# Three GRU graph layers: four second-layer states turned by VectorE and DRAM, the last layer later in the order, x added by GpSimd

### What is the reference?

```python
def _gru_cell(inp, h, w_ih, w_hh, b_ih, b_hh):
    gi = inp @ w_ih.T + b_ih
    gh = h @ w_hh.T + b_hh
    i_r, i_z, i_n = jnp.split(gi, 3, axis=-1)
    h_r, h_z, h_n = jnp.split(gh, 3, axis=-1)
    r = jax.nn.sigmoid(i_r + h_r)
    z = jax.nn.sigmoid(i_z + h_z)
    n = jnp.tanh(i_n + r * h_n)
    return (1.0 - z) * n + z * h
A = (adj != 0).astype(x.dtype)
h = jnp.maximum(_layernorm(x, axis=-1), 0.0)
for i in range(3):
    m = jnp.einsum('bnd,de->bne', h, weight[i])
    aggr = jnp.einsum('bst,bsd->btd', A, m)
    h = _gru_cell(aggr, h, w_ih, w_hh, b_ih, b_hh)
return x + h
```

### Which lines change?

Four things change. The order is that of before up to group 8; from there on the last layer runs four groups behind the first one instead of three, and near the end the item (3, 12) stands between (2, 14) and (2, 15). Of the second-layer states, those of groups 5, 7, 9 and 11 go by VectorE's block turns and DRAM, as most of the first layer's do, instead of by TensorE's turns and ScalarE's copies. In the last layer ScalarE multiplies the turned x by `H_SCALE` in place, GpSimd adds it to the kept part (VectorE did the addition, with the scale in the same instruction), and VectorE's last operation takes the scale out again. GpSimd's addition stands right behind the kept part, ahead of the low part of the state before it.

```diff
@@ -34,9 +34,13 @@
 
 
 
+
+FAR = 8
 ORDER = ([(1, 0), (1, 1), (1, 2), (2, 0), (1, 3), (2, 1), (3, 0)]
-         + [i for g in range(4, GROUPS) for i in ((1, g), (2, g - 2), (3, g - 3))]
-         + [(2, GROUPS - 2), (2, GROUPS - 1)] + [(3, g) for g in range(GROUPS - 3, GROUPS)])
+         + [i for g in range(4, FAR) for i in ((1, g), (2, g - 2), (3, g - 3))]
+         + [(1, FAR), (2, FAR - 2)]
+         + [i for g in range(FAR + 1, GROUPS) for i in ((1, g), (2, g - 2), (3, g - 4))]
+         + [(2, GROUPS - 2), (3, GROUPS - 4), (2, GROUPS - 1)] + [(3, g) for g in range(GROUPS - 3, GROUPS)])
 ITEMS = len(ORDER)
 AT = {item: n for n, item in enumerate(ORDER)}
 
@@ -45,7 +49,8 @@
 
 TURNED_FIRST = range(5)
 BOUNCED_FIRST = [g for g in range(GROUPS) if g not in TURNED_FIRST]
-BOUNCED_STATES = [(1, g) for g in range(2, GROUPS - 1)]
+BOUNCED_STATES = [i for i in ORDER if i[0] < LAYERS and i[1] < GROUPS - 1 and AT[i[0] + 1, i[1]] - AT[i] > 5
+                  and (i[0] == 1 or i[1] % 2 == 1)]
 TURNED_STATES = [i for i in ORDER if i[0] < LAYERS and i not in BOUNCED_STATES]
 
 
@@ -191,6 +196,7 @@
         s_r, s_z, s_rn, s_tanh = sem("s_r"), sem("s_z"), sem("s_rn"), sem("s_tanh")
         s_fresh, s_kept, s_state, s_with_x = sem("s_fresh"), sem("s_kept"), sem("s_state"), sem("s_with_x")
         s_hi, s_lo, s_flip = sem("s_hi"), sem("s_lo"), sem("s_flip")
+        s_scaled_x = sem("s_scaled_x")
         s_turn, s_nodes, s_nodes_act = sem("s_turn"), sem("s_nodes"), sem("s_nodes_act")
 
         block = ctx.enter_context(nc.Block())
@@ -539,6 +545,11 @@
                 act.wait_ge(s_agg, n + 1)
                 act.activation(u16[:, n % 2, 0, :], ps_u[:, :], ACT.Copy, scale=U_SCALE).then_inc(s_uhi, 1)
 
+            def scaled_x(g):
+                act.wait_ge(s_xt[g % SLOTS], (g // SLOTS + 1) * 16)
+                t = x_turned[:, g % SLOTS, :]
+                act.activation(t, t, ACT.Copy, scale=H_SCALE).then_inc(s_scaled_x, 1)
+
             def state_hi(it):
                 layer, g = it
                 act.wait_ge(s_state, AT[it] + 1)
@@ -565,6 +576,8 @@
                     weights_hi(NN)
                 if b2 is not None and b2[0] < LAYERS:
                     state_hi(b2)
+                if it is not None and it[0] == LAYERS:
+                    scaled_x(it[1])
                 for g in at_step(NORM_B, m):
                     if NORM_A[g] < m:
                         normalise(g, (2, 3))
@@ -722,17 +735,8 @@
                 else:
                     dve.wait_ge(s_with_x, g + 1)
                     wait_before(dve, s_store[g % SLOTS], g // SLOTS * 16)
-                    dve.tensor_tensor(result[:, g % SLOTS, :], kept[:, n % 2, :], ps_n[n % 2][:, :],
-                                      ALU.subtract).then_inc(s_state, 1)
-
-            def with_x(it):
-
-                _, g = it
-                t = kept[:, AT[it] % 2, :]
-                dve.wait_ge(s_kept, AT[it] + 1)
-                dve.wait_ge(s_xt[g % SLOTS], (g // SLOTS + 1) * 16)
-                dve.scalar_tensor_tensor(out=t, in0=t, scalar=1.0 / H_SCALE, in1=x_turned[:, g % SLOTS, :],
-                                         op0=ALU.mult, op1=ALU.add).then_inc(s_with_x, 1)
+                    dve.scalar_tensor_tensor(out=result[:, g % SLOTS, :], in0=kept[:, n % 2, :], scalar=1.0 / H_SCALE,
+                                             in1=ps_n[n % 2][:, :], op0=ALU.mult, op1=ALU.subtract).then_inc(s_state, 1)
 
             def turned_nodes(it):
                 layer, g = it
@@ -782,8 +786,6 @@
                     if what not in SOON and what not in BY_SCALAR:
                         turned_nodes(what)
                 if b1 is not None:
-                    if b1[0] == LAYERS:
-                        with_x(b1)
                     fresh_part(b1)
                 for what in at_step(TURN, m):
                     if what in SOON:
@@ -872,6 +874,14 @@
                 pool.tensor_tensor(kept[:, n % 2, :], z_sb[:, n % 2, :], state[:, layer - 1, g % SLOTS, :],
                                    ALU.mult).then_inc(s_kept, 1)
 
+            def with_x(it):
+
+                _, g = it
+                t = kept[:, AT[it] % 2, :]
+                pool.wait_ge(s_kept, AT[it] + 1)
+                pool.wait_ge(s_scaled_x, g + 1)
+                pool.tensor_tensor(t, t, x_turned[:, g % SLOTS, :], ALU.add).then_inc(s_with_x, 1)
+
             def state_lo(it):
                 layer, g = it
                 pool.wait_ge(s_hi, splits(it))
@@ -882,6 +892,8 @@
                 _, b1, b2, _ = back
                 if b1 is not None:
                     kept_part(b1)
+                    if b1[0] == LAYERS:
+                        with_x(b1)
                 if b2 is not None and b2[0] < LAYERS:
                     state_lo(b2)
                 for g in at_step(NODES0_LO, m):
```

### What did one profiled run look like?

The page is one execution under the profiler, slowest core; times in us unless marked ns, Lnnn a source line. Parts: engine busy times, 40 slices in busy tenths (PEclk is TensorE's granted clock), DMA queues, the critical chain, the costliest instruction groups (busy, mean ns, idle before and its releaser), DMA issues.

```text
span 246.0 us, 4684 instructions
## 1 busy us (share of the span) xinstructions
PE 231.0 (94%) x1471; PEld 119.8 (49%) x1471; DVE 202.5 (82%) x417; ACT 192.5 (78%) x325; POOL 163.4 (66%) x175
## 2 busy tenths in 40 slices
PE   7789899799999999999999999999999999999981
PEld 2344454344555555545455555554554555554530
DVE  2987798979997979797979989797969777694874
ACT  2687787798988888989889898889876776875651
POOL 1856798879696868686886968686748274353322
PEclk9999999999999999999999999999999999999998
DMA  6935230473856839394857565565646542600012
GB/s 232 324 98 170 86 103 29 91 166 77 168 185 150 195 89 206 94 198 98 172 131 135 146 112 171 81 190 73 165 73 147 109 106 47 127 22 21 0 47 85
DMA packets 79017, 30.27 MB, mean 123 GB/s; under 512 B 56848, under 2 KB 69264, under 8 KB 78992
## 3 DMA queue, kind: packets, MB, share of 16 engines
q1 hardware_dynamic: 78704, 29.37, 50.8%
q10 hardware_dynamic: 288, 0.59, 0.7%
HBM read 19.47 MB, written 10.49 MB: 122 GB/s over the span
## 4 chain that ended last, share of the span: by engine, by line
PE 76%; DVE 12%; issue 5%; ACT 3%; DMA 2%; POOL 1%; POOLq 1%; DVEq 0%; ACTq 0%
PE ps_r L337 7%; PE ps_z L341 7%; PE ps_z L338 7%; PE ps_r L341 7%; PE ps_r L338 7%; PE ps_z L337 7%; PE ps_u L381 4%; PE ps_n L337 4%; PE ps_u L382 4%; PE ps_n L426 4%; PE ps_n L424 4%; PE ps_n L425 4%; PE ps_n L341 4%; PE ps_n L338 4%; PE ps_turn L434 3%
## 5 line engine op out<-in xcount | busy, mean ns | idle before, releaser
L872 POOL TENSOR_TENSOR kept<-z_sb,state 128x512 f32<-128x512 f32 x48 | 61.1, 1273 | 60.6 <-ACT z_sb L520 53.2
L534 ACT ACTIVATE ps_n<-ps_n,w_hid_sb,back_scale 128x512 f32<-128x512 f32 x48 | 36.0, 751 | 36.2 <-PE ps_n L426 36.2
L709 DVE SCALAR_TENSOR_TENSOR ps_n<-z_sb,ps_n 128x512 f32<-128x512 f32 x48 | 33.1, 689 | 31.7 <-ACT ps_n L534 31.7
L520 ACT ACTIVATE z_sb<-ps_z,gate_bias,back_scale 128x512 f32<-128x512 f32 x48 | 37.3, 777 | 1.0 <-PE ps_z L341 1.0
L878 POOL TENSOR_TENSOR parts<-state,parts 128x512 f16<-128x512 f32 x32 | 37.0, 1157 | 0.3 <-ACT parts L546 0.2
L527 ACT ACTIVATE r_sb<-ps_r,gate_bias,back_scale 128x512 f32<-128x512 f32 x48 | 37.0, 771 | 0.0
L702 DVE SCALAR_TENSOR_TENSOR ps_n<-ps_n,bhn_scaled,r_sb 128x512 f32<-128x512 f32 x48 | 36.0, 750 | 0.0
L695 DVE SCALAR_TENSOR_TENSOR u<-ps_u,u 128x512 f16<-128x512 f32 x48 | 32.7, 682 | 0.7 <-ACT u L540 0.4
L540 ACT ACTIVATE u<-ps_u 128x512 f16<-128x512 f32 x48 | 28.8, 601 | 4.5 <-PE ps_u L382 4.5
L502 ACT ACTIVATE normed<-x_all,shift,inv_std 128x128 f32<-128x128 f32 x64 | 27.7, 497 | 4.9 <-POOL shift L852 4.9
L381 PE MATMUL ps_u<-adj_one,nodes 128*128 128x128 f16 x192 | 26.6, 219 | 3.0 <-DVE nodes L741 3.0
(11 more groups left out here) (104 smaller groups left out, 539.3 us busy)
## 6 DMA issues: line engine op xcount, KB each, us to landing
bounce<-flipped SPq DMA_DIRECT2D x96, 64.0 KB, 2.3
x_all<-in_x_n SPq DMA_DIRECT2D x16, 256.0 KB, 3.5
adj_int<-in_adj SPq DMA_DIRECT2D x16, 256.0 KB, 4.1
x_turned<-in_x_f SPq DMA_DIRECT2D x16, 256.0 KB, 3.5
out_h<-result SPq DMA_DIRECT2D x16, 256.0 KB, 2.8
nodes<-bounce SPq DMA_DIRECT2D x52, 64.0 KB, 3.2
parts<-bounce SPq DMA_DIRECT2D x11, 256.0 KB, 2.9
w_in_sb<-in_w_in ACTq DMA_DIRECT2D x1, 384.0 KB, 4.4
```

The source lines that it names most:

```text
L520: act.activation(z_sb[:, n % 2, :], ps_z[n % 2][:, :], ACT.Sigmoid, bias=gate_bias[:, Z:Z + 1], scale=back_scale[:, Z:Z + 1]).then_inc(s_z, 1)
L534: act.activation(bank[:, :], bank[:, :], ACT.Tanh, bias=bias_ih[:, NN:NN + 1], scale=back_scale[:, NN:NN + 1]).then_inc(s_tanh, 1)
L709: dve.scalar_tensor_tensor(out=ps_n[n % 2][:, :], in0=z_sb[:, n % 2, :], scalar=1.0, in1=ps_n[n % 2][:, :], op0=ALU.subtract, op1=ALU.mult ...
L872: pool.tensor_tensor(kept[:, n % 2, :], z_sb[:, n % 2, :], state[:, layer - 1, g % SLOTS, :], ALU.mult).then_inc(s_kept, 1)
```

### How long did it take before?

| what | value |
|---|---|
| time, median of 3 runs | 248.41 us (248.04 to 248.57) |
| the profiled execution | 247.77 us, its span 246.0 us |
| TensorE (PE) busy | 231.0 us, 94% |
| VectorE (DVE) busy | 202.5 us, 82% |
| ScalarE (ACT) busy | 192.5 us, 78% |
| GpSimd (POOL) busy | 163.4 us, 66% |
| mean granted TensorE clock | 0.995 |
| the chain that ended last | PE 76%, DVE 12%, issue 5%, ACT 3% |
| DMA engines, main queue | 50.8% of 16 engines' span |

### Faster or slower?

The kernel now needs 6.2% more time.

The changed kernel takes 264.22 us (median of 6 runs) against 248.49 us for the kernel before (6 runs): a ratio of 1.0624, with a 95% interval of 1.0576 to 1.0671. That is 15.5 us slower, and outside the range given.

A forecast was written before the change was run, and what follows sets the result against it. TensorE was taken as the bound, busy 231.0 of 246.0 us; 2.4 us gained from turns and one wait, less 1.2 us of stalls behind GpSimd, made 1.2 us less: 247.2 us, range 245.7 to 249.5 us.

The forecast's parts named there:

- the one that left the queue out of the sum: Sum for the whole kernel: 2.4 - 1.2 = 1.2 us less, with no term for the DMA queue's added bounces.
- way to the other side: GpSimd's addition and four extra bounces on one DMA queue lose 0.4 us per three items: 250.0 us; slower: chance 0.28.
- TensorE's gain of 2.4 us: Four turns of 0.45 us off TensorE (1.8 us), plus one of two aggregation waits near the end gone (0.65 us).
- GpSimd's slack of 1.3 us ahead of a turn: Between low part and turn after last-layer items; the 1.2 us addition goes ahead, stalling about eight turns 0.15 us each.
- VectorE: forecast to lose 7.2 us of work net: VectorE gains four block turns of 1.24 us and loses 16 additions of 0.76 us.
- its gain at the end: Group 14's second-layer state is followed by its last layer four items later, not three; one wait goes, 0.65 us.

### Why was the prediction wrong?

Forecast was 247.2 us, 1.2 us less than before; measured were 264.22, 15.5 us more. The kernel before took 248.05 us beside most of the runs told here and 248.41 beside the others; costs are differences of the ratios to it, times 248.4 us.

**The main cause.** The second-layer bounces (the states turned by VectorE, written to DRAM and read back), through the order of the one DMA queue. With their four states turned by TensorE again and all else kept, the kernel took 255.36 us: they cost 8.4 us net. Of this, the bounce of group 5 costs 5.1 us (without it alone: 258.63 us). In its step the queue had to issue the writes of two bounces, eight DMAs in 3.87 us, then a load and a read, and the read of group 5's nodes was issued from 127.84 to 130.79 us. TensorE waited 3.8 us for them, and the granted clock of the ten microseconds from 130 us was 0.66, which made one step 2.7 us longer (7.52 us, with 4.78 before). The two block turns in that one step also made VectorE late, and TensorE waited 1.2 us for it. That the queue made these nodes late is read from its timeline; no run changed its order there. The later bounces suffer from periods of three in the queue: 19.6 us, with up to 3.9 us in which it issues nothing and waits for writes to land, where TensorE needs 13.0. With only the order of writes and reads in the queue changed, for the last 24 of the 48 items, and every transfer and block turn kept, the kernel took 257.4 us, 6.5 us less, and of the four late waits (4.6 us behind 180 us) none was left. About 1.5 of the 6.5 us come from a clock that came back earlier behind the first stall, and that differs between executions of one kernel.

**Where the prediction failed.** The step that failed is the one that left the queue out of the sum. The prediction bounded the change by TensorE, VectorE, ScalarE and GpSimd, gave the added bounces a cost on VectorE alone, and put the queue only into the way to the other side, where it and GpSimd together had 0.4 us a period, 4 us in all. The page before showed a DMA share of 50.8%, which looks like room; but the queue that issues was within 0.6 us of TensorE's period (12.8 against 13.4 us, from its timeline). An added bounce costs it about 1.9 us of writes, 2.4 us of reads and the wait for the landing between them, where 0.6 us was free in that period; the turn on TensorE that it replaces costs 0.45. In the stretch from 173 to 175 us the DMA engines were busy for 0.03 of the time while the queue waited.

The Trainium skill, page "DMA: Bandwidth & Descriptors", section "Two DMAs through the same engine are not ordered", says that the issuing engine has to wait on the first DMA's semaphore before it issues a dependent one. The trace agrees that this wait stands on the issuing queue: 39.8 us in total there in the changed kernel (21.9 ahead of the reads of nodes, 17.9 ahead of those of parts). The kernel before has 40.2 us of it, so its total didn't grow; it was there already and filled the queue, to which the four bounces added 32 issues. With the writes ahead of the reads it was 20.9 us.

**TensorE's gain of 2.4 us (four turns of 0.45 us less, and one wait of 0.65 us less at the end): right in size, kept only in part.** Without a turn a step takes 4.33 us and not 4.78, four times 0.45. With the new order alone the step at the end takes 4.78 us and not 5.43, too. But in the changed kernel the two steps ahead of the last item take 11.2 us together and not 10.9, since the last turn waits 1.03 us for GpSimd's low part: there the addition used up the gain of the order.

**GpSimd's slack of 1.3 us ahead of a turn, used up by the addition, with 0.15 us of stall for each of eight turns (1.2 us): mechanism right, size wrong.** With the addition alone moved to GpSimd, in the order of before, the kernel took 252.43 us, 3.9 us more. The addition and its hand-over delay the low part by 1.34 us, and the low part takes 1.41 us and not 1.16; the step with a turn is 0.37 us longer, not 0.15, in eight steps, and 0.3 in two more.

**VectorE: forecast to lose 7.2 us of work net, busy as long as before (202.4 and 202.5 us).** The additions (0.76 us each) are gone and the four block turns are there as forecast; but its comparisons of the adjacency took 12.8 us in total and not 7.4, a term that the prediction did not have.

**The strongest way to the other side.** The prediction named for it GpSimd's order and the extra bounces on the one queue, with 250.0 us: the right parts, but 14 us short.

**The new order (the last layer four groups behind the first one from group 9 on): taken as free but for its gain at the end.** Alone it made the kernel 1.4 us slower (249.83 us). All preparation of groups 9 and up is tied to their first-layer items, which come one step earlier, while the last layer's items of groups below 5 stay; VectorE and GpSimd get more in the same steps in the transition. Together with the addition on GpSimd (255.36 us with both) it costs 7.1 us, 1.8 more than the two apart (7.1 - 1.4 - 3.9). No run separates this, but the trace shows where GpSimd gets too much in one step: the turn at 101.54 us in the changed kernel waited 1.29 us for GpSimd, whose kept part began only at 97.58, behind a state part that ended there:

```profile
96.47 1.15 POOL L864 TENSOR_TENSOR state<-parts 128x512 f32<-128x512 f16 x1
97.58 1.26 POOL L874 TENSOR_TENSOR kept<-z_sb,state 128x512 f32<-128x512 f32 x1
98.92 1.27 POOL L883 TENSOR_TENSOR kept<-kept,x_turned 128x512 f32<-128x512 f32 x1
100.14 1.34 POOL L888 TENSOR_TENSOR parts<-state,parts 128x512 f16<-128x512 f32 x1
```

**What stays open.** Whether a second queue for the added bounces would have made them pay wasn't tried, nor was the stall of 3.8 us taken away by a change of the queue's order. Why the clock came back earlier behind a stall of 3.5 us with the writes first, and of 4.4 us with the addition on VectorE (6.06 and 6.25 us for the step, against 7.52 behind 3.8 us) isn't known.

### What carries over to other kernels?

A queue that issues DMAs in order is an engine with a period of its own: add up, from its timeline, the issue times and the waits for landings over one period, and compare the sum with that of the bound engine, before moving work onto it; the share of busy DMA engines, 50.8% before and 53.3% after, did not show it here. Where a read must wait for its own write to land, issue other ready work between the two. And slack in one engine's order (here 1.3 us on GpSimd) is used up by a piece of the same size: count the hand-over and the slower neighbour too, and see whether a shifted order brings two such pieces into one step.

### What did the runs show of the hardware?

- Four writes of a bounce (64 KB each) took 1.9 us to issue and four reads 2.4. The read behind a write was most often released 1.3 to 2 us after the end of the write's issue, and once 3.9 us after it, with the DMA engines nearly idle (share 0.03 from 173 to 175 us).
- VectorE's comparison of the adjacency (int32 to f16) took from 0.38 to 1.4 us, by what GpSimd did beside it. Its median is 398 ns before, 384 with the addition alone moved to GpSimd, 419 with the new order alone, and 929 in the changed kernel, so it follows the step into which it falls and not the addition as such. With the new order alone one took 1.06 us beside GpSimd's low part; in the changed kernel one took 1.29 us beside GpSimd's addition:

```profile
84.02 1.26 POOL L883 TENSOR_TENSOR kept<-kept,x_turned 128x512 f32<-128x512 f32 x1
84.28 1.29 DVE L665 TENSOR_SCALAR adj_one<-adj_int 128x512 f16<-128x512 int32 x1
```

The Trainium skill, page "GPSIMD Engine Reference", section "Specifications", has the SBUF interfaces of GpSimd shared with VectorE, with contention when VectorE's instruction is in a 2-port perf mode or has two SBUF inputs. The rows agree that an instruction can take longer while the other engine works; which of the two cases this is they don't show, and no run here measured the cost by itself.
- A wait of TensorE of 3.8 us was followed by ten microseconds at a granted clock of 0.66, waits of 3.5 and 4.4 us in two of the other kernels by such a stretch at 0.83; those of 1.8 us and less were followed by no such stretch.
